# One attention pipeline inside another stage's slots: the transposes, the scores and the residual are issued in other places

## The chip, the cores and the metric

The kernel runs on one core of a Trainium2 chip (trn2). The metric is the device time of one execution in microseconds (us). Three timed runs of the kernel before gave a median of 1088.93 us, from 1087.58 to 1089.6 us.

## The reference

Two transformer layers run on x of shape (8, 512, 128), batch b = 0 to 7, in float32. The change lies in the attention of the first layer:

```
h = layernorm(x) * (1 + ca) + sa
q, k, v = split(h @ Wqkv + bqkv)
attn = softmax(q @ k.T / sqrt(128))      # one head, 512 x 512 for each b
x = x + ga * ((attn @ v) @ Wout + bout)
h = layernorm(x) * (1 + cb) + sb
x = x + gb * fp4_ffn(h)                  # activations and weights rounded to FP4, silu gate
```

The second layer (16 heads with a decaying bias, then a ternary feed-forward with GELU) follows and isn't touched.

## The kernel before, in words

Each engine's instruction stream is written out by hand and runs in its order; semaphores alone order the engines among each other. An engine whose next instruction waits holds back all that is behind it in its stream. `layer0` runs from about 32 us to a gate of all engines at 368.5 us, and puts two threads into one stream per engine.

**The main thread** is `attention0`, in blocks u = 0 to 49. Block u handles 128 query rows: g = u // 4 is the batch and a = u % 4 the row tile; u = 0 to 31 hold scores. A block has five slots, and `go(first, last)` runs some of them. Slots 0 to 3 run one step of `beside()` and one step of `side`; slot 4 runs `beside()` in even blocks alone. So two blocks hold nine steps of the second thread.

- `scores(u)` (TensorE, L434): the 128 x 512 scores into bank psS, once the exponential of u - 1 has read the bank.
- `softmax(u)`: the row maximum on VectorE (L481), the exponential on ScalarE (L520) into one of two E buffers.
- `turn_exp(u)` (TensorE, L441): four transposes of E. `keep_exp(u)` (ScalarE, L527) copies them to PT.
- For the batch before: `values` (L450, two of four tiles at a time), `keep_out` (L533), `project` (L457), `sums` (VectorE reciprocal, L486), `residual` (VectorE, L495), and the add to x on GpSimd (L556).

**`side`** is the projection of the batch after: norm and `xh` (ScalarE, L387, four instructions), transposes (L339), `hT` (L391), then q, k and v, each a matmul into the one bank psA (L343, L346, L350) and a ScalarE copy (L396, L401, L406).

**`beside()`** steps the thread of `ffn0`. At its full depth, from block 15 on, it does this for two row tiles in two blocks: nine quantising steps on VectorE (L576 to L602), one GpSimd product `hq` (L611), two groups of three transposes (`turn_tile`, L816) with two copies (L855), two output matmuls (L825). Spread over four blocks it also quantises the next input `xq` (L611, transposes L728, copy L749) and for each of four row tiles n does gate (L738), silu (ScalarE, L756), up (L741) and the product on VectorE (L766). The gate of tile n waits for silu n - 1, since there is one gate bank; up n waits for product n - 1. Its norm (`2xh`, L690) waits through `s_rows` for the add of L556. From step 166 (block 36) on, a third thread prepares the second layer's operands in the same slots; its first slot waits for the last add of L556.

The exponential and silu live in different tables of ScalarE; the compiler puts a table load ahead of an activation where the table changes along the stream. Copies and identities change none.

The order of the streams in blocks 16 to 19, read from the code (numbers are u for attention, n for the row tiles, b for batches; "|" parts the blocks):

```
TensorE  PV 3a, turn 16, score 17, T xq, gate 4, up 4, T hq 0 | gate 5, up 5, T hq 1, down 0,
         PV 3b, T xh 5, turn 17, score 18, gate 6, up 6, down 1 | gate 7, up 7, q, project 3,
         turn 18, score 19, k, T hq 2 | T hq 3, down 2, v, turn 19, score 20, down 3
ScalarE  exp 16, keep 16, xqT | silu 4, hqT, xh 5, exp 17, 2xh, silu 5, hqT, keep_out, hT, keep 17 |
         silu 6, exp 18, silu 7, q, keep 18 | hqT, k, exp 19, hqT, v, keep 19
```

Of the kernel before, what the change touches and what calls it, by code (L numbers as in the profile page):

```python
# [12 lines left out]
ALU = mybir.AluOpType  # L13
# [3 lines left out]
B, T, D = 8, 512, 128  # L17
# [15 lines left out]
def tiles(ap, n=NT):  # L33
    return ap.rearrange("p (t c) -> p t c", t=n)
# [10 lines left out]
def step(side, n=1):  # L45

    for _ in range(n):
        next(side, None)
# [95 lines left out]
def blank(n):  # L144
    for _ in range(n):
        yield
# [158 lines left out]
def attention0(c, t, sh, ahead):  # L305
# [3 lines left out]
    pe, dve, act, pool, sp, bank = c.pe, c.dve, c.act, c.pool, c.sp, c.bank  # L309
    SCALE = float(D) ** -0.5  # L310
    TOTAL = B * NT
# [6 lines left out]
    s_pv, s_out, s_rsum, s_proj, s_Y, s_add, s_bias = signals[20:27]  # L318
# [61 lines left out]
    def project_act(b):  # L380
        p = b % 2
        yield from blank(4)
        act.wait_ge(s_shift, b + 1)
        if b:
            act.wait_ge(s_xT, b)
        for i in range(NT):
            a = act.activation(xh[:, i * D:(i + 1) * D], sh.x(b)[:, i * D:(i + 1) * D], ACT.Identity, bias=shift[:, i:i + 1], scale=sh.rstd[:, i:i + 1])  # L387
        a.then_inc(s_xh, 1)
        yield from blank(3)
        act.wait_ge(s_xT, b + 1)  # L390
        act.activation(hT, psA, ACT.Identity, bias=sh.chan["sa0"][:, b:b + 1], scale=sh.chan["ca0"][:, b:b + 1]).then_inc(s_hT, 1)  # L391
        yield from blank(3)
        act.wait_ge(s_qmm, b + 1)
        if b >= 2:
            act.wait_ge(s_score, NT * (b - 1))
        act.activation(qT[p], psA, ACT.Identity, bias=bq[:, 0:1], scale=SCALE).then_inc(s_q, 1)  # L396
        yield from blank(2)
        act.wait_ge(s_kmm, b + 1)
        if b >= 2:
            act.wait_ge(s_score, NT * (b - 1))  # L400
        act.activation(kT[p], psA, ACT.Identity, bias=bq[:, 1:2]).then_inc(s_k, 1)  # L401
        yield from blank(2)
        act.wait_ge(s_vmm, b + 1)
        if b >= 2:
            act.wait_ge(s_pv, b - 1)
        act.activation(v_[p], psA, ACT.Copy).then_inc(s_v, 1)  # L406
        yield from blank(2)

    def blocks(make, beside):


        side = iter(())
        for u in range(ahead.blocks):
            g, a = divmod(u, NT)
            if a == 0:
                side = make(g + 1) if g + 1 < B else iter(())

            def go(first, last):
                for i in range(first, last):
                    if i < 4 or u % 2 == 0:  # L420
                        beside()
                    if i < 4:
                        step(side)
            yield u, g, a, go

    def on_pe(beside):
        def scores(u):
            g, a = divmod(u, NT)
            if u:
                pe.wait_ge(s_exp, u)  # L430
            if a == 0:
                pe.wait_ge(s_q, g + 1)
                pe.wait_ge(s_k, g + 1)
            pe.matmul(psS, qT[g % 2][:, a * P:(a + 1) * P], kT[g % 2], start=True, stop=True).then_inc(s_score, 1)  # L434

        def turn_exp(u):
            pe.wait_ge(s_exp, u + 1)
            if u:
                pe.wait_ge(s_keep, u)
            for k in range(NT):  # L440
                m = pe.transpose(psP[:, k * P:(k + 1) * P], E_[u % 2][:, k * P:(k + 1) * P], sh.ident)  # L441
            m.then_inc(s_turn, 1)

        def values(g, k):
            if k == 0:
                pe.wait_ge(s_keep, NT * (g + 1))
                pe.wait_ge(s_v, g + 1)
                if g:
                    pe.wait_ge(s_Y, g)
            m = pe.matmul(psO, v_[g % 2][:, k * P:(k + 1) * P], PT[g % 2][:, k * T:(k + 1) * T], start=k == 0, stop=k == NT - 1)  # L450
            if k == NT - 1:
                m.then_inc(s_pv, 1)

        def project(g):
            pe.wait_ge(s_out, g + 1)
            for a in range(NT):
                m = pe.matmul(psO[:, a * D:(a + 1) * D], oT[:, a * P:(a + 1) * P], wo, start=True, stop=True)  # L457
            m.then_inc(s_proj, 1)

        pe.wait_ge(s_w, 48)  # L460
        step(project_pe(0), STEPS)
        scores(0)
        for u, g, a, go in blocks(project_pe, beside):
            go(0, 2)
            if a < 2 and 1 <= g <= B:
                values(g - 1, 2 * a)
                values(g - 1, 2 * a + 1)
            if a == 2 and 1 <= g <= B:
                project(g - 1)
            go(2, 3)  # L470
            if u < TOTAL:
                turn_exp(u)
            if u + 1 < TOTAL:
                scores(u + 1)
            go(3, 5)

    def on_dve(beside):
        def softmax(u):
            n = u % (2 * NT)
            dve.wait_ge(s_score, u + 1)  # L480
            dve.tensor_reduce(nm[:, n:n + 1], psS, AX.X, ALU.max, negate=True).then_inc(s_max, 1)  # L481

        def sums(g):
            n = g % 2 * NT
            dve.wait_ge(s_exp, NT * (g + 1))
            dve.reciprocal(rsum[:, n:n + NT], ssum[:, n:n + NT]).then_inc(s_rsum, 1)  # L486

        def residual(g):
            dve.wait_ge(s_proj, g + 1)
            dve.wait_ge(s_rsum, g + 1)  # L490
            if g:
                dve.wait_ge(s_add, g)
            for a in range(NT):
                n = g % 2 * NT + a
                v = dve.scalar_tensor_tensor(Y[:, a * D:(a + 1) * D], psO[:, a * D:(a + 1) * D], rsum[:, n:n + 1], sh.row("ga0", g), ALU.mult, ALU.mult)  # L495
            v.then_inc(s_Y, 1)

        dve.wait_ge(s_w, 48)
        dve.tensor_scalar(bq[:, 0:1], bq[:, 0:1], SCALE, None, ALU.mult).then_inc(s_bq, 1)
        step(project_dve(0), STEPS)  # L500
        for u, g, a, go in blocks(project_dve, beside):
            if u < TOTAL:
                softmax(u)
            go(0, 1)
            if a == 0 and 1 <= g <= B:
                sums(g - 1)
            go(1, 4)
            if a == 2 and 1 <= g <= B:
                residual(g - 1)
            if u == 2:  # L510
                ahead.complete_dve()
            go(4, 5)

    def on_act(beside):
        def softmax(u):
            n = u % (2 * NT)
            act.wait_ge(s_max, u + 1)
            if u >= 2:
                act.wait_ge(s_turn, u - 1)
            act.activation(E_[u % 2], psS, ACT.Exp, bias=nm[:, n:n + 1], accum_out=ssum[:, n:n + 1]).then_inc(s_exp, 1)  # L520

        def keep_exp(u):
            g, a = divmod(u, NT)
            act.wait_ge(s_turn, u + 1)
            if a == 0 and g >= 2:
                act.wait_ge(s_pv, g - 1)
            act.activation(tiles(PT[g % 2])[:, :, a * P:(a + 1) * P], tiles(psP), ACT.Copy).then_inc(s_keep, 1)  # L527

        def keep_out(g):
            act.wait_ge(s_pv, g + 1)  # L530
            if g:
                act.wait_ge(s_proj, g)
            act.activation(oT, psO, ACT.Copy).then_inc(s_out, 1)  # L533

        act.wait_ge(s_w, 48)
        act.wait_ge(s_bq, 1)
        step(project_act(0), STEPS)
        for u, g, a, go in blocks(project_act, beside):
            go(0, 1)
            if u < TOTAL:  # L540
                softmax(u)
            go(1, 3)
            if a == 1 and 1 <= g <= B:
                keep_out(g - 1)
            go(3, 4)
            if u < TOTAL:
                keep_exp(u)
            go(4, 5)

    def on_pool(beside):  # L550
        step(project_pool(0), STEPS)
        for u, g, a, go in blocks(project_pool, beside):
            if a == 3 and 1 <= g <= B:
                pool.wait_ge(s_Y, g)
                pool.wait_ge(s_bias, g)
                pool.tensor_tensor(sh.x(g - 1), sh.x(g - 1), Y, ALU.add).then_inc(s_add, 1)  # L556
            go(0, 4)
            if a == 1 and g < B:

                pool.wait_ge(s_xh, g + 1)  # L560
                pool.tensor_tensor(tiles(sh.x(g)), tiles(sh.x(g)), over(sh.row("bg0", g), NT), ALU.add).then_inc(s_bias, 1)
            go(4, 5)
# [1679 lines left out]
```

## Time and profile before

| what | us |
|---|---|
| median of three timed runs | 1088.93 |
| the profiled execution, its own time | 1087.58 |
| its span | 1086.3 |
| TensorE busy in the span | 887.1 |
| VectorE busy | 752.3 |
| ScalarE busy | 656.3 |
| GpSimd busy | 405.9 |

PE is TensorE's matmuls, PEld its weight loads, DVE is VectorE, ACT is ScalarE and POOL is GpSimd. A timeline row gives the start in us from the start of the span, the time it took, the engine, the line of the kernel, the operation and its tiles, how many instructions were merged into the row, and in brackets the idle time of the engine before it with what ended that. Names of tiles are those of the memory used: the attention's q, k, v and PT lie in "ring", E in "raw", oT in "L", Y in "sq". A float32 matmul shows as two instructions.

### The profile page before, as it was taken

What the parts mean: (1) busy time and instruction counts of PE and PEld (TensorE: products, weight loads), DVE (VectorE), ACT (ScalarE), POOL (GpSimd) and SP (SyncE); (2) the same over time, 40 slices, a digit from 0 to 9 for tenths busy, and PEclk for the clock granted to TensorE, in tenths of its full rate; (3) what the DMA queues carried; (4) which work ended last, traced back from release to release, by engine and by line L of the source; (5) the groups of instructions that cost most, each with busy time, mean ns of one, the idle gap of its engine ahead of it and who ended that gap; (6) DMA issues with size and microseconds to landing.
All of it is one profiled execution on the core that took longest, in us unless ns stands there. A gap on an engine that the chain in (4) does not pass through costs nothing.

```text
span 1086.3 us, 25488 instructions
## 1 busy us (share of the span) xinstructions
PE 887.1 (82%) x9999; PEld 536.4 (49%) x9999; DVE 752.3 (69%) x1784; ACT 656.3 (60%) x1152; POOL 405.9 (37%) x664
## 2 busy tenths in 40 slices
PE   3578788877555669898998989899989868998987
PEld 1244445544343446565665656556555543544434
DVE  7365677688767477868778686877868646666653
ACT  4365778773523436575756567575656747776865
POOL 2123344544477454536454543646322310101000
PEclk7588999898785659999999999999999999999999
DMA  5000000000032426253342625334353100000000
GB/s 142 18 3 1 0 1 1 1 1 0 1 100 57 117 64 168 53 137 93 94 117 76 162 52 140 83 94 118 101 127 100 32 2 1 21 1 21 1 21 20
DMA packets 70698, 63.60 MB, mean 59 GB/s; under 512 B 30600, under 2 KB 62824, under 8 KB 70576
## 3 DMA queue, kind: packets, MB, share of 16 engines
q1 hardware_dynamic: 70064, 61.90, 21.5%
q8 instruction: 83, 1.36, 0.6%
q14 instruction: 39, 0.32, 0.1%
q10 hardware_dynamic: 512, 0.02, 0.0%
HBM read 34.02 MB, written 27.36 MB: 57 GB/s over the span
## 4 chain that ended last, share of the span: by engine, by line
PE 43%; DVE 11%; issue 4%; ACT 4%; POOL 1%; SPq 1%; DMA 1%; DVEq 0%; POOLq 0%; ACTq 0%
PE bank L2042 12%; PE bank L1623 7%; PE bank L1598 3%; PE bank L1563 3%; PE bank L1571 3%; PE bank L1579 2%; PE bank L1560 2%; PE bank L1553 2%; DVE bank L1706 1%; ACT 4g L2100 1%; PE bank L1631 1%; PE bank L1589 1%; DVE 4f L2136 1%; PE bank L1586 1%; DVE roots L1272 1%
## 5 line engine op out<-in xcount | busy, mean ns | idle before, releaser
L1784 ACT ACTIVATE ET<-bank 64x512 f32<-64x512 f32 x128 | 75.4, 589 | 102.1 <-PE bank L1589 101.2
L2123 DVE TENSOR_TENSOR act<-4f,act 128x512 f16<-128x512 f32 x96 | 66.4, 691 | 57.3 <-ACT act L2090 57.1
L1779 ACT ACTIVATE ET<-bank 128x768 f32<-128x768 f32 x128 | 103.1, 806 | 2.4
L1711 DVE TENSOR_TENSOR bank<-bank,WT 128x256 f32<-128x256 f32 x128 | 55.2, 431 | 51.0 <-PE bank L1579 50.9
L1706 DVE TENSOR_TENSOR bank<-bank,W 128x256 f32<-128x256 f32 x128 | 54.6, 427 | 51.1 <-PE bank L1553 51.1
L1716 DVE TENSOR_REDUCE mo<-bank 128x4 f32<-128x512 f32 x128 | 87.8, 686 | 3.1 <-PE bank L1563 2.9
L1623 PE MATMUL bank<-ET,vv 128*32 128x128 f32 (+2 forms) x1792 | 89.1, 323 | 0.8 <-DVE O L1741 0.8
L2090 ACT ACTIVATE act<-4f 128x512 f16<-128x512 f32 x96 | 60.4, 630 | 28.3 <-DVE 4f L2136 26.3
L1724 DVE TENSOR_REDUCE mo<-bank 128x3 f32<-128x384 f32 x128 | 70.0, 546 | 0.0
L1725 DVE TENSOR_REDUCE mo<-bank 128x3 f32<-128x384 f32 x128 | 69.9, 546 | 0.0
L1563 PE MATMUL bank<-maskq,identh 128*64 128x512 bf16 x256 | 63.4, 400 | 0.0
L2042 PE MATMUL bank<-act,std 128*128 128x512 f16 x256 | 58.1, 389 | 0.0
L2042 PE MATMUL bank<-act,cp 128*128 128x512 f16 x256 | 56.6, 379 | 0.0
L1560 PE MATMUL bank<-ring 128*64 128x128 f16 x256 | 28.3, 238 | 33.7 <-DVE bank L1706 33.7
L1623 PEld LDWEIGHTS bank<-ET,vv 128*32 128x32 f32 x1792 | 43.6, 109 | 23.8 <-issue 22.2
L1785 ACT ACTIVATE ET<-bank 64x256 f32<-64x256 f32 x128 | 48.4, 378 | 1.5
L766 DVE TENSOR_TENSOR h<-bank,g 128x352 f32<-128x352 f32 x32 | 16.5, 516 | 46.8 <-ACT g L756 40.8
L2111 ACT ACTIVATE 4f<-bank,roots 128x512 f32<-128x512 f32 x64 | 43.2, 676 | 7.0 <-PE bank L2042 6.9
L1589 PE MATMUL bank<-maskk,identh 128*64 128x256 bf16 x256 | 47.3, 274 | 0.0
L481 DVE TENSOR_REDUCE nm<-bank 128x1 f32<-128x512 f32 x32 | 21.9, 685 | 33.9 <-PE bank L434 33.8
L2160 POOL TENSOR_TENSOR X<-X,4Y 128x512 f32<-128x512 f32 x8 | 10.1, 1266 | 91.5 <-DVE 4Y L2149 91.5
L1377 POOL TENSOR_TENSOR M<-cp 128x192 f32<-128x192 f32 (+2 forms) x48 | 22.0, 458 | 58.6 <-ACT cp L1328 58.6
(377 smaller groups left out, 2564.9 us busy)
## 6 DMA issues: line engine op xcount, KB each, us to landing
ring<-scr_q SPq DMA_DIRECT2D x16, 324.0 KB
QO<-scr_q SPq DMA_DIRECT2D x16, 324.0 KB
ring<-scr_a SPq DMA_DIRECT2D x16, 252.0 KB
KA<-scr_a SPq DMA_DIRECT2D x16, 252.0 KB
ring<-scr_k SPq DMA_DIRECT2D x16, 168.0 KB
KB<-scr_k SPq DMA_DIRECT2D x16, 168.0 KB
scr_a<-dk SPq DMA_DIRECT2D x8, 288.0 KB, 2.6
X<-in_x SPq DMA_DIRECT2D x8, 256.0 KB, 5.0
```

The costliest lines, as they stand in the source:

```text
L1563: m = pe.matmul(tiles(psD[z, :]), sh.identh[:, z], over(maskq, NT), start=False, stop=True, skip_group_check=True)
L1589: m = pe.matmul(half(psDT[z, :], 0), sh.identh[:, z], over(maskk, NT), start=False, stop=True, skip_group_check=True)
L1623: m = pe.matmul(psO[r:r + 32, c0:c1], vv[b % NV][:, v0:v0 + 32], ET[n % NE][:, e0:e0 + c1 - c0], start=c0 == 0, stop=k == NT - 1, skip_gro ...
L1706: dve.tensor_tensor(half(psD, 1), half(psD, 1), over(W[:, h * HB:(h + 1) * HB], NT), ALU.mult).then_inc(s_wq, 1)
L1716: dve.tensor_reduce(tiles(mo[g % 2][:, x * NT * NT:(x + 1) * NT * NT])[:, :, NT - 1], tiles(psD), AX.X, ALU.max).then_inc(s_ra, 1)
L1724: dve.tensor_reduce(to[:, 12:15], tiles(psX[:, 0:3 * P], 3), AX.X, ALU.max).then_inc(s_rb, 1)
L1725: dve.tensor_reduce(to[:, 6:11:2], tiles(psX[:, 512:512 + 3 * P], 3), AX.X, ALU.max).then_inc(s_rc, 1)
L1779: act.activation(ET[n % NE][:, T:SEG * P], psXT[:, 0:NP * P], ACT.Exp).then_inc(s_expo, 1)
L1784: act.activation(to[0:HB, :], psDT[0:HB, :], ACT.Exp)
L2042: m = pe.matmul(to, l, r, start=n == 0, stop=n == len(todo) - 1)
L2090: act.activation(act_[s][layer % 2][0][:, o * T:(o + 1) * T], f32_[f % 3], ACT.Copy).then_inc(s_hi, 1)
L2123: dve.tensor_tensor(lo, f32_[f % 3], hi, ALU.subtract).then_inc(s_lo, 1)
```

## The change

Five things move; no instruction is added or removed by hand.

1. TensorE: `turn_exp(u)` moves from slot 3 of block u to the start of block u + 1. `scores(u + 1)` moves from slot 3 to the end of block u, behind slots 3 and 4.
2. ScalarE: the exponential moves ahead of slot 0; `keep_exp(u)` moves from slot 4 of block u behind slot 0 of block u + 1.
3. `values` moves from the tiles a = 0, 1 to a = 1, 2; `keep_out` and `project` each one block later (a = 2 and a = 3).
4. `residual` and the add of L556 move to a = 0 of the next group, that is two blocks and one block later; `sums` moves to a = 2.
5. ScalarE's q and k copies of `side` move one slot earlier, and v too, by one blank step less.

```
         act.activation(hT, psA, ...)
-        yield from blank(3)
+        yield from blank(2)
...
         act.activation(v_[p], psA, ACT.Copy).then_inc(s_v, 1)
-        yield from blank(2)
+        yield from blank(3)
...
     # on_pe
+            if 0 < u <= TOTAL:
+                turn_exp(u - 1)
             go(0, 2)
-            if a < 2 and 1 <= g <= B:
-                values(g - 1, 2 * a)
-                values(g - 1, 2 * a + 1)
-            if a == 2 and 1 <= g <= B:
+            if a in (1, 2) and 1 <= g <= B:
+                values(g - 1, 2 * a - 2)
+                values(g - 1, 2 * a - 1)
+            go(2, 3)
+            if a == 3 and 1 <= g <= B:
                 project(g - 1)
-            go(2, 3)
-            if u < TOTAL:
-                turn_exp(u)
+            go(3, 5)
             if u + 1 < TOTAL:
                 scores(u + 1)
-            go(3, 5)
...
     # on_dve
             go(0, 1)
-            if a == 0 and 1 <= g <= B:
-                sums(g - 1)
+            if a == 0 and 2 <= g <= B + 1:
+                residual(g - 2)
             go(1, 4)
             if a == 2 and 1 <= g <= B:
-                residual(g - 1)
+                sums(g - 1)
...
     # on_act
-            go(0, 1)
             if u < TOTAL:
                 softmax(u)
+            go(0, 1)
+            if 0 < u <= TOTAL:
+                keep_exp(u - 1)
             go(1, 3)
-            if a == 1 and 1 <= g <= B:
+            if a == 2 and 1 <= g <= B:
                 keep_out(g - 1)
-            go(3, 4)
-            if u < TOTAL:
-                keep_exp(u)
-            go(4, 5)
+            go(3, 5)
...
     # on_pool
-            if a == 3 and 1 <= g <= B:
-                pool.wait_ge(s_Y, g)
-                pool.wait_ge(s_bias, g)
-                pool.tensor_tensor(sh.x(g - 1), sh.x(g - 1), Y, ALU.add).then_inc(s_add, 1)
-            go(0, 4)
+            go(0, 1)
+            if a == 0 and 2 <= g <= B + 1:
+                pool.wait_ge(s_Y, g - 1)
+                pool.wait_ge(s_bias, g - 1)
+                pool.tensor_tensor(sh.x(g - 2), sh.x(g - 2), Y, ALU.add).then_inc(s_add, 1)
+            go(1, 4)
```

The streams of blocks 16 to 19 after the change:

```
TensorE  turn 15, T xq, gate 4, up 4, T hq 0, score 17 | turn 16, gate 5, up 5, T hq 1, down 0,
         PV 3a, T xh 5, gate 6, up 6, down 1, score 18 | turn 17, gate 7, up 7, q, PV 3b, k,
         T hq 2, score 19 | turn 18, T hq 3, down 2, v, project 3, down 3, score 20
ScalarE  exp 16, keep 15, xqT | exp 17, silu 4, hqT, xh 5, keep 16, 2xh, silu 5, hqT, hT |
         exp 18, silu 6, keep 17, q, silu 7, keep_out, k | exp 19, hqT, keep 18, v, hqT
```

## Rows read from the trace of the kernel before

**Rows 1.** The page of the whole kernel, its first line

```profile
span 1086.3 us, 25488 instructions
```

**Rows 2.** Busy us by stretch of PE, PEld, DVE, ACT, POOL; then granted clock

```profile
92.00:98.00 6.00, 5.85 (x16) 3.79 (x17) 1.82 (x4) 3.82 (x9) 2.46 (x2) 0.50 0.00 0
130.10:159.00 28.90, 23.80 (x113) 14.47 (x112) 21.99 (x62) 22.93 (x41) 12.16 (x11) 1.00 0.00 1
189.00:221.00 32.00, 26.98 (x114) 16.21 (x112) 23.68 (x63) 23.26 (x41) 13.72 (x12) 0.89 0.00 1
```

**Rows 3.** Groups by line on ScalarE, 20 to 300 us: busy, mean ns

```profile
L756 ACT ACT_TABLE_LOAD x15 | 19.2, 1283 | 0.3
...
L520 ACT ACT_TABLE_LOAD x14 | 18.0, 1283 | 0.3
```

**Rows 4.** The timeline of ScalarE at blocks 8 and 12: start us, us

```profile
84.62 0.69 ACT L520 ACTIVATE raw<-bank,nm 128x512 f32<-128x512 f32 x1 [0.94 <-DVE nm L481]
...
104.93 0.69 ACT L520 ACTIVATE raw<-bank,nm 128x512 f32<-128x512 f32 x1 [0.94 <-DVE nm L481]
```

**Rows 5.** The timeline of ScalarE, blocks 16 to 19: start us, us

```profile
130.14 0.69 ACT L520 ACTIVATE raw<-bank,nm 128x512 f32<-128x512 f32 x1 [1.57 <-DVE nm L481]
...
134.93 0.46 ACT L756 ACTIVATE g<-bank 128x352 f32<-128x352 f32 x1
...
137.13 1.65 ACT L387 ACTIVATE ring<-X,1shift,rstd 128x128 f32<-128x128 f32 x4 [0.16 <-POOL 1shift L377]
...
140.09 0.69 ACT L520 ACTIVATE raw<-bank,nm 128x512 f32<-128x512 f32 x1
...
142.42 1.28 ACT L756 ACT_TABLE_LOAD   x1
143.72 0.46 ACT L756 ACTIVATE g<-bank 128x352 f32<-128x352 f32 x1
...
146.06 0.49 ACT L756 ACTIVATE g<-bank 128x352 f32<-128x352 f32 x1
...
154.98 0.69 ACT L520 ACTIVATE raw<-bank,nm 128x512 f32<-128x512 f32 x1
```

**Rows 6.** The timeline of VectorE, blocks 16 to 32: start us, us

```profile
129.42 0.68 DVE L481 TENSOR_REDUCE nm<-bank 128x1 f32<-128x512 f32 x1
...
136.55 0.68 DVE L481 TENSOR_REDUCE nm<-bank 128x1 f32<-128x512 f32 x1
...
152.35 1.12 DVE L495 SCALAR_TENSOR_TENSOR sq<-bank,rsum,rows 128x128 f32<-128x128 f32 x4
...
158.28 0.68 DVE L481 TENSOR_REDUCE nm<-bank 128x1 f32<-128x512 f32 x1
...
188.18 0.68 DVE L481 TENSOR_REDUCE nm<-bank 128x1 f32<-128x512 f32 x1
...
219.74 0.68 DVE L481 TENSOR_REDUCE nm<-bank 128x1 f32<-128x512 f32 x1
...
247.39 0.52 DVE L596 TENSOR_SCALAR qb_w<-qb_w 128x704 f32<-128x704 f32 x1
```

**Rows 7.** The timeline of TensorE, blocks 16 to 18: start us, us

```profile
131.46 1.02 PE L434 MATMUL bank<-ring 128*128 128x512 f32 x2
...
135.90 0.55 PE L816 MATMUL bank<-ident,hq 128*128 128x128 f32 x3 [0.77 <-POOL hq L611]
...
144.23 0.86 PE L738 MATMUL bank<-wgT,xqT 128*128 128x352 f32 x2 [0.93 <-ACT g L756]
144.93 0.79 PE L741 MATMUL bank<-wuT,xqT 128*128 128x352 f32 x2
145.56 0.83 PE L825 MATMUL bank<-wdT,hqT 128*128 128x128 f32 x6
```

**Rows 8.** The timeline of GpSimd, blocks 16 to 19: start us, us

```profile
134.46 1.38 POOL L611 TENSOR_TENSOR hq<-qb_u,qb_scale 128x704 f32<-128x704 f32 x1 [2.18 <-DVE qb_u L602]
...
153.55 1.27 POOL L556 TENSOR_TENSOR X<-X,sq 128x512 f32<-128x512 f32 x1 [2.94 <-DVE sq L495]
```

## The prediction, made before the changed kernel ran

> **What bounds the kernel now.** I read the page first: a span of 1086.3 us [rows 1]. The change touches only the first layer's attention, so the next view is the table by stretch. It shows that in the groups of four blocks where both threads run, no engine is full: in 28.9 us TensorE is busy 23.8, VectorE 22.0, ScalarE 22.9 [rows 2]. No engine's work is the bound there; the bound is the order in which the engines wait for each other, so I went on to the timelines, engine by engine, and laid them beside the streams written out above. Everything ends in one gate at 368.5 us, and the feed-forward's steps are tied to the blocks, so each microsecond that a block starts later is a microsecond of the kernel. The starts of the row maxima of u = 16, 20, 24 and 28 give the length of a group: 28.86, 29.90 and 31.56 us [rows 6].
>
> Two things to see in ScalarE's timeline. Silu 4 runs at 134.93, before exp 17 at 140.09; silu 5 starts at 143.72 and silu 6 at 146.06, only 2.34 later, with no exponential between them [rows 5]. And each change of table costs a load of 1.28 us: 15 + 14 of them [rows 3].
>
> **What the change takes away.** Counting changes of table along the stream for all blocks gives 29 before (as the rows have it) and 21 after. A full group goes from six to four, since exp 17 no longer stands between silu 4 and 5, nor exp 18 between silu 6 and 7. That is 8 x 1.28 = 10.3 us of ScalarE, of which 2 x 1.28 per full group lies in the walk below. The Trainium skill (ScalarE: Activation LUTs, "What ACT_TABLE_LOAD costs") gives about 2.66 us for a switch with its drain, an estimate of 21.3 us for eight; here the activation starts 1.30 after the load does (142.42, 143.72 [rows 5]), so the trace does not agree with the larger figure.
>
> **What it adds: the walk through blocks 16 to 19.** No new kind of work appears. Durations are those of the rows; for those that have no row of their own I take the nearest in size as an estimate: 0.5 and 0.4 for ScalarE's copies (the exponential of 512 columns is 0.69, silu 0.46 [rows 5], less the overlap of neighbours) and 0.9 for the q, k, v and project matmuls (a score is 1.02 [rows 7], 0.87 where the next overlaps it). I start at max 16 at 129.42 as in the trace and follow the new streams.
>
> *Block 16.* VectorE now does residual 2 (1.12) here in place of the reciprocal of `sums` (0.1): what follows is 1.0 late. It was feeding `hq` on GpSimd, which started at 134.46 and took 1.38 [rows 8]; now 135.4 to 136.8. GpSimd's add, 1.27 [rows 8], now sits between xq and hq and ends about 134.3, before hq's input is there: it costs nothing. Score 17 used to run at 131.46, ahead of all this [rows 7]. Now it stands behind gate 4, up 4 and T hq 0 (which started at 135.90 [rows 7], right after hq): T hq 136.85, score 17 137.2 to 138.2. Max 17 starts at 138.25 (136.55 before [rows 6]), exp 17 at 138.95.
>
> *Block 17.* Behind exp 17 (0.8 with its read of the sum) come a load 1.30, silu 4 0.4, hqT 0.4, xh 1.65, keep 0.5, 2xh 1.65: silu 5 starts at 145.7. Before it was 143.72. So +2.0, with one load already saved.
>
> *From silu 5 to silu 6.* Here is the main loss. Before, silu 6 stood ahead of exp 18 and needed only gate 6. Now exp 18 is ahead of silu 6, and score 18 is behind gate 6, up 6 and down 1, of which gate 6 waits for silu 5. One after another: silu 5 0.50, gate 0.70, up 0.63, down 0.67 (the distances of the starts, and 0.83 less the overlap [rows 7]), score 1.02, max 0.72, exp 0.88 with the read, load 1.30, with hand-overs of 0.03 to 0.05: 6.55 where the trace had 2.34. Silu 6 starts at 152.3, +6.2.
>
> *From silu 6 to exp 19.* Silu 6 0.5, gate 7 and up 7 1.4, the q matmul 0.9, `values` 1.75 (two products of a score's size, 0.87 each), k 0.87, T hq 0.36, score 19 1.02, max 19 0.72: exp 19 starts at 159.8 against 154.98 [rows 5], +4.8. The load ahead of exp 19 is hidden in that wait, and one load is gone.
>
> *Block 19.* Exp 19 is now first, so hqT comes after it: exp 0.9, hqT 0.5, T hq 0.36, down 0.67, v 0.9, project 0.9, and the last down waits for the second hqT, which stands behind the v copy; then score 20. Exp 19 to max 20 is 6.2; before it was 3.3. Max 20 starts at 166.0 against 158.28: **+7.7 us for a full group**, which repeats, as VectorE is then waiting for score 20 as it was for score 16. Groups 16, 20 and 24 are full: 3 x 7.7 = 23.1.
>
> *The other groups,* walked in the same way. Blocks 0 to 7: the loop exp, score, max, exp loses the transposes from between exp and score, and exp no longer waits behind xh; against that the scores now stand behind the transposes of xh, q and k. I find -0.8 for blocks 0 to 3 and +1.3 for 4 to 7: +0.5 at block 8 (84.62 before [rows 4]). Blocks 8 to 11: residual 0 (1.12) and its add (1.27) now stand directly ahead of the norm that waits for x, max 9 is behind that on VectorE, and exp 9, 2xh and xh behind it on ScalarE: +2.4. Blocks 12 to 15 (from 104.93 [rows 4] to 130.14 [rows 5]): residual 1 and its add go ahead of xq 0, 3.2 late, and exp 14 and 15 get the silu loop: +3.5. Blocks 28 to 31 (219.74 to 247.39 for the first quantising step after them [rows 6]) have no projection; residual +1.0 and silu 5 to silu 6 +4.2, less a hidden load: +4.7. From block 32 on only the last residual is left, 1.1 later in a dense stretch of VectorE: +1.0. Sum: 0.5 + 2.4 + 3.5 + 23.1 + 4.7 + 1.0 = **+35.2 us**.
>
> **TensorE's clock.** The clock went to 1.2 GHz (0.50) in 92 to 98 us [rows 2], after TensorE had waited for xh, and in part of the group of block 24 (0.89 on average [rows 2]); that group took 31.56, 1.7 more than the 29.90 before it [rows 6]. In the walk TensorE stands still 3 us or so twice in each full group (for xqT, and for silu 6). I take one more spell at the lower clock in each of the groups 12, 16 and 20: 3 x 1.7 = 5, bounds 0 and two spells in each of five groups, 17, less the one there is: 15. The Trainium skill (TensorE: Matmul & The Clock Gate, "HAM oscillation") warns of loops in which each wait ends in a cold start; by it the upper bound would be nearer.
>
> Sum against the profiled execution's own time: 1087.58 + 35.2 + 5 = 1127.8. The walk takes each wait as exact, and where several orders meet some lateness is absorbed by slack I don't see; I take 2 off. The profiled time is 1.35 below the median of the runs, which is less than what I can resolve. Prediction 1126 us.
>
> **The rivals.**
> - *Faster: the table loads are the bound.* If ScalarE sets the length of a full group, two loads fewer per group are what counts: 1087.6 - 10.3 = 1077.3. For it: from xh at 137.13 to silu 6 at 146.06 seven of ScalarE's instructions and two loads follow each other closely [rows 5]. Against: ScalarE is busy 22.9 of 28.9 [rows 2] and the new order puts a score's round trip in front of silu 6. It decides if score 18 ends before the silus' work on ScalarE does; in the walk it ends 2 us after ScalarE has run dry. By the Trainium skill (ScalarE: Activation LUTs, "Table sets: the hidden batching unit") work of one table should be done together, which is what this order does. 0.12.
> - *No change:* VectorE's 22 us and the waits hide it. VectorE has 7 us of slack per group, but exactly the waits that I lengthen are its idle time. About 1088. 0.04.
> - *A smaller loss:* only the loop from silu 5 to 6 costs (4.2 in each of four groups and half in block 12), and block 19 catches up: 4.5 x 4.2 = 19, 1106. For it: half of my +7.7 is made in places where several waits end close together. 0.19.
> - *A larger loss:* the clock stays at 1.2 GHz through much of the full groups. TensorE has about 15 us per group in the chain of the walk; half of it at half speed is +7.5 in each of four groups, less the 5 above: 1151. 0.08.
> - The forecast, 1126, own range 1113 to 1142: 0.57.
>
> A measurement of this kernel can't tell less than 0.2% (2.2 us) from no change. Faster 0.12, same 0.04, slower 0.84. The range reaches down over the smaller loss and up over part of the larger: 1096 to 1147.
>
> **What would show it.** 21 table loads in place of 29, silu 4 and 5 without one between. Silu 5 to silu 6 about 6.5 us in each full group (2.34 before), silu 6 behind an exponential. Max 17 about 8.8 after max 16 (7.13 before). Max 16 to max 20 about 36.6 (28.86). ScalarE's busy time 10 us less, VectorE's the same. TensorE's clock lower on average between 100 and 250 us. The second layer as long as before. It would be wrong if gate 6, up 6 and down 1 were done before exp 17's round ends, so that score 18 were early; or if the groups before block 16 gained from the shorter loop of exponentials more than I find.

## The result, and the profile after

The changed kernel takes 1132.75 us (median of four runs, 1128.18 to 1135.46) against 1088.26 for the kernel before on the same chip (1086.38 to 1089.6): a ratio of 1.0406, 95% interval 1.0384 to 1.0426. The forecast of 1126 us was 0.6% below it. The sign was right, and so were most of the waits that the walk named in a full group. One term was much too small, that of TensorE's clock, and a part of the change that the prediction gave no term, the earlier copies of q, k and v, hid part of that. The profiled execution took 1133.09 us.

The first lines of its page, which answer to [rows 1] and to the table of before:

```profile
span 1131.8 us, 25480 instructions
...
PE 899.8 (80%) x9999; PEld 547.3 (48%) x9999; DVE 753.2 (67%) x1784; ACT 645.6 (57%) x1144; POOL 407.5 (36%) x664
```

ScalarE lost eight table loads: eight instructions fewer and 10.7 us less busy time (656.3 before). VectorE and GpSimd did the same work. TensorE did the same work too and was busy 12.7 us longer (887.1 before): more of it ran at the lower clock, as the rows below show.

The groups by line on ScalarE, 20 to 350 us, answer to [rows 3], 29 loads there and 21 here:

```profile
L756 ACT ACT_TABLE_LOAD x11 | 14.1, 1283 | 0.2
...
L520 ACT ACT_TABLE_LOAD x10 | 12.8, 1283 | 0.2
```

VectorE's timeline, the maxima of blocks 16 to 20 and the first work behind the gate of all engines:

```profile
133.80 0.69 DVE L481 TENSOR_REDUCE nm<-bank 128x1 f32<-128x512 f32 x1
...
144.07 0.69 DVE L481 TENSOR_REDUCE nm<-bank 128x1 f32<-128x512 f32 x1 [1.65 <-PE bank L434]
...
156.26 0.69 DVE L481 TENSOR_REDUCE nm<-bank 128x1 f32<-128x512 f32 x1 [3.25 <-PE bank L434]
...
167.44 0.69 DVE L481 TENSOR_REDUCE nm<-bank 128x1 f32<-128x512 f32 x1 [1.09 <-PE bank L434]
...
174.54 0.69 DVE L481 TENSOR_REDUCE nm<-bank 128x1 f32<-128x512 f32 x1 [2.29 <-PE bank L434]
...
413.99 2.19 DVE L1752 MEMSET ET<- 64x256 f32 x8 [2.54 <-DVEq L74]
```

The group of block 16 is now 174.54 - 133.80 = 40.7 us long, where it was 28.86 [rows 6]. The maxima of blocks 20, 24 and 28 start at 174.54, 218.62 and 259.97, so the next groups take 44.1 and 41.4. The same row behind the gate stood at 369.50 before: +44.5 us at the gate, and what follows is as long as it was within 1 us (717.8 for 716.8). Where the 44.5 arose: 4.4 by block 16 (129.42 to 133.80), 35.9 in the three full groups (126.2 for 90.3), 4.2 from block 28 to the gate.

The windows of the full groups, then two pieces of the first of them (busy PE, PEld, DVE, ACT, POOL, and the granted clock), against 1.00 and 0.89 in [rows 2]:

```profile
133.80:174.50 40.70, 28.84 (x110) 17.40 (x111) 22.60 (x61) 20.35 (x38) 11.95 (x11) 0.83 0.00 1
174.50:218.60 44.10, 31.54 (x114) 19.36 (x113) 23.48 (x61) 20.35 (x38) 13.56 (x12) 0.77 0.00 0
218.60:260.00 41.40, 28.84 (x115) 17.67 (x114) 23.51 (x62) 20.35 (x38) 13.58 (x12) 0.84 0.00 1
...
134.00:144.00 10.00, 6.10 (x15) 3.22 (x16) 8.34 (x31) 1.86 (x4) 6.52 (x7) 0.66 0.00 0
144.00:156.00 12.00, 9.07 (x38) 5.83 (x37) 3.82 (x7) 9.23 (x18) 4.05 (x4) 0.86 0.01 1
```

No engine became full. VectorE is busy as before (22.6), ScalarE less (20.35 for 22.9), and the group is 12 us longer. That is how a chain across engines looks in a table of busy times: every share falls.

Now the chain itself. ScalarE's timeline from exponential 17 to exponential 19, the counterpart of [rows 5]:

```profile
144.79 0.69 ACT L520 ACTIVATE raw<-bank,nm 128x512 f32<-128x512 f32 x1 [6.39 <-DVE nm L481]
...
145.59 1.28 ACT L756 ACT_TABLE_LOAD   x1
146.88 0.46 ACT L756 ACTIVATE g<-bank 128x352 f32<-128x352 f32 x1
...
151.17 0.45 ACT L756 ACTIVATE g<-bank 128x352 f32<-128x352 f32 x1
...
154.34 1.28 ACT L520 ACT_TABLE_LOAD   x1
156.99 0.69 ACT L520 ACTIVATE raw<-bank,nm 128x512 f32<-128x512 f32 x1 [1.36 <-DVE nm L481]
...
159.07 0.46 ACT L756 ACTIVATE g<-bank 128x352 f32<-128x352 f32 x1
...
168.25 0.69 ACT L520 ACTIVATE raw<-bank,nm 128x512 f32<-128x512 f32 x1
```

ScalarE stands still for 6.39 us for max 17, and silu 4, whose gate has been there since about 140, waits behind exponential 17. Silu 5 to silu 6 is 7.90 us with an exponential between them (2.34 before). TensorE's timeline of the same blocks, the counterpart of [rows 7]:

```profile
136.71 1.05 PE L728 MATMUL bank<-ident,xq 128*128 128x128 f32 x4 [4.16 <-POOL xq L611]
138.45 1.54 PE L738 MATMUL bank<-wgT,xqT 128*128 128x352 f32 x2 [0.69 <-ACT xqT L749]
...
141.67 0.90 PE L816 MATMUL bank<-ident,hq 128*128 128x128 f32 x3 [0.50 <-POOL hq L611]
142.36 1.67 PE L434 MATMUL bank<-ring 128*128 128x512 f32 x2
...
147.40 1.54 PE L738 MATMUL bank<-wgT,xqT 128*128 128x352 f32 x2 [2.93 <-ACT g L756]
148.73 1.38 PE L741 MATMUL bank<-wuT,xqT 128*128 128x352 f32 x2
...
153.34 0.76 PE L738 MATMUL bank<-wgT,xqT 128*128 128x352 f32 x2
...
159.59 0.86 PE L738 MATMUL bank<-wgT,xqT 128*128 128x352 f32 x2 [2.93 <-ACT g L756]
...
161.10 1.92 PE L343 MATMUL bank<-ring,roots 128*128 128x512 f32 x2
162.81 2.54 PE L450 MATMUL bank<-ring 128*128 128x512 f32 x4
```

A gate of 0.86 or 0.76 us is at 2.4 GHz, one of 1.54 at 1.2 GHz. Score 17 (1.67 for 1.02), gate 5 and the q matmul (1.92 for 1.02) lie on the chain, and all ran at the lower clock or partly so. Gate 4 was slow too but cost nothing: behind up 4 TensorE still waited 0.50 us for hq.

### The profile page after: what moved, and what is told of

It reads as the page before. It is cut to its first block, busy times and chain, and to the rows that moved or that the text cites. A ratio compares the mean times of both kernels' runs of the same rounds, so it can differ in the third digit from the quotient of the medians.

```text
span 1131.8 us, 25480 instructions
## 1 busy us (share of the span) xinstructions
PE 899.8 (80%) x9999; PEld 547.3 (48%) x9999; DVE 753.2 (67%) x1784; ACT 645.6 (57%) x1144; POOL 407.5 (36%) x664
## 3 DMA queue, kind: packets, MB, share of 16 engines
q8 instruction: 83, 1.36, 0.5%
## 4 chain that ended last, share of the span: by engine, by line
PE 41%; DVE 10%; issue 4%; ACT 4%; POOL 1%; SPq 1%; DMA 1%; DVEq 0%; POOLq 0%; ACTq 0%
PE bank L2042 11%; PE bank L1623 6%; PE bank L1598 3%; PE bank L1563 2%; PE bank L1571 2%; PE bank L1579 2%; PE bank L1560 2%; PE bank L1553 2%; DVE bank L1706 1%; ACT 4g L2100 1%; PE bank L1631 1%; PE bank L1589 1%; DVE 4f L2136 1%; PE bank L1586 1%; DVE roots L1272 1%
## 5 line engine op out<-in xcount | busy, mean ns | idle before, releaser
L738 PE MATMUL bank<-wgT,xqT 128*128 128x352 f32 x64 | 35.8, 651 | 32.8 <-ACT g L756 27.3
L520 ACT ACTIVATE raw<-bank,nm 128x512 f32<-128x512 f32 x32 | 22.0, 687 | 65.4 <-DVE nm L481 65.4
```

## The experiments

Twelve kernels ran. "Before" is the kernel before, timed on the same chip beside each batch: 1088.04 us in the first (the four kernels below "after"), 1089.36 in the second (the next four, on another chip), 1086.51 in the third. Differences in the text are between medians, except for the two smallest, +4 and -3 us, which are the ratio applied to before (the medians give +3 and -2). The table gives the result of each with its interval; the last two columns are from the profiled execution, maxima 16 to 20 as the length of the first full group.

| kernel | median us | ratio to before (95%) | first full group | at block 16 |
|---|---|---|---|---|
| before | 1088.26 | 1 | 28.9 | 129.4 |
| after | 1132.75 | 1.0406 (1.0384 to 1.0426) | 40.7 | 133.8 |
| after, scores early | 1116.35 | 1.028 (1.0232 to 1.0328) | 37.3 | 135.3 |
| after, exponential behind slot 0 | 1106.79 | 1.0181 (1.0147 to 1.0216) | 32.5 | 135.6 |
| before, only the tail moved | 1099.36 | 1.0107 (1.0074 to 1.0141) | 30.4 | 137.9 |
| after, with filler matmuls | 1125.16 | 1.0331 (1.0289 to 1.0374) | 40.1 | 133.6 |
| before, only exponential first | 1109.38 | 1.0186 (1.0153 to 1.0219) | 32.7 | 134.8 |
| before, only scores late | 1092.39 | 1.0039 (1.0019 to 1.0058) | 29.4 | 127.5 |
| before, only turn late | 1087.31 | 0.997 (0.9951 to 0.9989) | 31.5 | 126.9 |
| after, both undone | 1099.93 | 1.0092 (1.0064 to 1.012) | 31.1 | 135.2 |
| before, exponential first and scores late | 1144.51 | 1.0516 (1.0491 to 1.0542) | 38.4 | 142.7 |
| after, value copies old | 1140.19 | 1.049 (1.0466 to 1.0514) | 38.9 | 137.8 |
| before, turn late to block 15 | 1087.36 | 1.0003 (0.9986 to 1.0021) | 31.5 | 126.8 |
| before, turn and scores late to 15 | 1090.0 | 1.0036 (1.0021 to 1.0051) | 29.8 | 128.1 |

### Undo one part of the change

Scores early, on the kernel after:

```
+            if u + 1 < TOTAL:
+                scores(u + 1)
             go(3, 5)
-            if u + 1 < TOTAL:
-                scores(u + 1)
```

> The changed kernel with scores(u + 1) alone put back ahead of slots 3 and 4; the exponential stays first on ScalarE, the transposes and the residual stay late. My theory (most of the loss is that a score now stands behind gate, up, down and T hq, while silu 6 stands behind the exponential of that score): score 18 runs ahead of gate 6, silu 5 to silu 6 falls from 7.9 us to 4.5 or less, max 16 to max 17 from 10.3 to about 7, and the kernel comes back to between 1075 and 1095 us; the table loads stay 21. Rival one (the late residual and add in front of the norm and of xq): the time stays above 1115 us. Rival two (the lower clock of TensorE by itself): also above 1115, since nothing fills TensorE.

Missed: 1116.35, far above the 1095 expected, and just where both rivals put it. 16 of the 44 us go, so the late scores are not the main cause by themselves. ScalarE's timeline of this kernel shows why:

```profile
144.51 0.69 ACT L520 ACTIVATE raw<-bank,nm 128x512 f32<-128x512 f32 x1 [5.03 <-DVE nm L481]
...
154.10 1.28 ACT L520 ACT_TABLE_LOAD   x1
155.39 0.69 ACT L520 ACTIVATE raw<-bank,nm 128x512 f32<-128x512 f32 x1
...
156.19 1.28 ACT L756 ACT_TABLE_LOAD   x1
157.48 0.46 ACT L756 ACTIVATE g<-bank 128x352 f32<-128x352 f32 x1
```

Score 17 is done early, but VectorE takes max 17 only at the head of its own block 17, at 143.79. So exponential 17, at the head of ScalarE's block, still waits 5.03 us, with silu 4 behind it. And both loads around exponential 18 now lie in the open. The two rivals, the tail and the clock, have runs of their own below.

The exponential behind slot 0 again, ahead of the copy of E, which stays where it is; on the kernel after, the scores staying late:

```
+            go(0, 1)
             if u < TOTAL:
                 softmax(u)
-            go(0, 1)
```

> The changed kernel with the exponential and keep_exp on ScalarE behind slot 0, so that silu 4 is ahead of exp 17 and silu 6 ahead of exp 18 again; the scores stay late. 29 table loads. My theory (the loss needs both, a late score and silu 6 behind its exponential): silu 5 to silu 6 falls to about 2.5 us, but exp 18 and exp 19 stay late by the score; about half of the loss goes, 1100 to 1118 us. Rival (what counts is ScalarE's busy time and its loads): eight more loads make it slower than the changed kernel, 1143 us.

As expected: 1106.79, so 26 of the 44 us go with this one move, although eight loads come back. Silu 5 to silu 6 takes 1.41 us (151.84 to 153.25).

Both undone, the two diffs above together, which leaves the late turn, the moved tail and the earlier q, k and v copies:

> The changed kernel with both undone: scores early and the exponential behind slot 0. What is left of the change is the late transposes, the moved tail (values to residual) and the early q, k, v copies. If the losses are those of e3 (the tail, 11 us) less the gain of the late transposes, then 1093 to 1100 us, 29 table loads. Rival (the two orders and the rest add up otherwise, the early q, k, v copies cost too): above 1103 us.

As expected, at the upper edge: 1099.93. With both undone 33 of the 44 us are gone, and what is left is about what the tail costs alone (below).

### Do one part alone

On the kernel before, the exponential ahead of slot 0 and nothing else:

```
-            go(0, 1)
             if u < TOTAL:
                 softmax(u)
+            go(0, 1)
             go(1, 3)
```

> The kernel before with one move: the exponential ahead of slot 0 on ScalarE. After the two partial undoings, my revised theory is that the exponential ahead of the silu is the main cause, since it ties silu 4 and silu 6 to the row maximum, which VectorE reaches only at the start of its block: silu 4 moves from 5.5 to 10 or 11 us after max 16, full groups from 30 to 34 or 35 us, the kernel to 1104 to 1115 us with 21 table loads. Rival (only the late scores make the early exponential cost; the loads saved pay): at most 1088 us, down to 1078.

As expected: +20 us. ScalarE in blocks 17 and 18 of this kernel, and TensorE's score 18:

```profile
142.66 0.69 ACT L520 ACTIVATE raw<-bank,nm 128x512 f32<-128x512 f32 x1 [3.65 <-DVE nm L481]
...
144.75 0.46 ACT L756 ACTIVATE g<-bank 128x352 f32<-128x352 f32 x1
...
156.32 0.46 ACT L756 ACTIVATE g<-bank 128x352 f32<-128x352 f32 x1
```

```profile
151.84 1.02 PE L434 MATMUL bank<-ring 128*128 128x512 f32 x2
```

Silu 4 starts 9.95 us after max 16 where it started 5.51 after it in the kernel before, and TensorE waits 3.43 us for it with gate 5.

Only the scores late:

```
+            go(3, 5)
             if u + 1 < TOTAL:
                 scores(u + 1)
-            go(3, 5)
```

> The kernel before with one move: scores(u + 1) behind slots 3 and 4, the transposes staying in slot 3. Revised theory: score 17 waits for hq, max 17 starts 8 to 9 us after max 16 in place of 7.1, but silus stay ahead of exponentials: 1 to 2 us per full group, the kernel 1090 to 1100 us. Rival (the first theory, that the place of the scores is what costs): 1105 us or more.

Only the turn and its copy one block later, the exponential staying behind slot 0:

```
+            if 0 < u <= TOTAL:
+                turn_exp(u - 1)
             go(0, 2)
...
-            if u < TOTAL:
-                turn_exp(u)
...
             if u < TOTAL:
                 softmax(u)
+            if 0 < u <= TOTAL:
+                keep_exp(u - 1)
...
-            go(3, 4)
-            if u < TOTAL:
-                keep_exp(u)
-            go(4, 5)
+            go(3, 5)
```

> The kernel before with one move: turn_exp(u) at the start of block u + 1 and keep_exp(u) behind slot 0 of block u + 1. It takes 0.5 us of transposes (1.1 at the lower clock) out of the loop exponential, score, maximum, exponential. Theory: only blocks 0 to 12 have that loop as their bound, a gain of 2 to 4 us, the rest as before: 1083 to 1088 us. Rival (the late copy holds values and so the tail back): 1092 us or more.

Both as expected, +4 and -3 us (1092.39 and 1087.31). Only the tail (values, copy, projection, sums, residual and add, which are points 3 and 4 of the change; the diff's hunks for them are taken over whole, of which the ones for `values` and `residual` are):

```
-            if a < 2 and 1 <= g <= B:
-                values(g - 1, 2 * a)
-                values(g - 1, 2 * a + 1)
+            if a in (1, 2) and 1 <= g <= B:
+                values(g - 1, 2 * a - 2)
+                values(g - 1, 2 * a - 1)
...
+            if a == 0 and 2 <= g <= B + 1:
+                residual(g - 2)
             go(1, 4)
-            if a == 2 and 1 <= g <= B:
-                residual(g - 1)
```

> The kernel before with values, keep_out, project, sums, residual and the add moved as in the change, everything else left. My theory: VectorE feeds hq 1.0 us later in each full group, which the rest of the group mostly hides, and residual and add come ahead of the norm in block 8 and of xq in block 12: 2.4 + 3 us; in all 3 to 10 us over before, 1091 to 1098 us. Rival (the tail is the main cause): 1110 us or more.

1099.36, one microsecond above the range: +11 us. In the profile 8.4 of them are there by block 16 (137.86 for 129.42) and 2.6 arise in the three full groups, so the tail is not what makes these long.

So four of the five parts alone give +20, +4, -3 and +11, 32 in all, where the whole change gives 44. That left about 12 us that none of the four has alone. The fifth, the copies of q, k and v, was not run on the kernel before; it was undone in the kernel after (below).

### The two suspects together

The diffs of "only the exponential first" and "only the scores late" together, on the kernel before:

> The kernel before with two parts of the change together: the exponential ahead of slot 0 on ScalarE, and scores(u+1) behind slots 3 and 4 on TensorE. Alone they cost 20 us and 4 us. If the two are independent: 1109 + 4 = 1113 us (1110 to 1116). If they multiply each other (the exponential at the head of ScalarE's queue waits for scores that come late, and the silus, and with them the gates, wait behind it): more than 1118 us, most of the 12 us by which the whole change exceeds the sum of its parts, so about 1125 us, with full groups of 38 us and more and a granted clock under 0.90 in them.

The kernel before with these two moves alone takes 1144.51 us: +58, where the two alone add up to 24, and more than the whole change costs. The additive rival falls. The expected 1125 was too low by 20. The gate comes 57.4 us later than before: 13.2 arise by block 16, 32.9 in the three full groups, 11.3 behind them, where the two alone add up to 3.5, 14.7 and 6.0. What follows looks at the first full group alone. TensorE's timeline there:

```profile
153.91 1.54 PE L738 MATMUL bank<-wgT,xqT 128*128 128x352 f32 x2 [3.37 <-ACT g L756]
155.25 1.38 PE L741 MATMUL bank<-wuT,xqT 128*128 128x352 f32 x2
156.42 0.84 PE L816 MATMUL bank<-ident,hq 128*128 128x128 f32 x3
157.06 1.48 PE L825 MATMUL bank<-wdT,hqT 128*128 128x128 f32 x6
158.34 2.20 PE L450 MATMUL bank<-ring 128*128 128x512 f32 x4
160.38 0.60 PE L339 MATMUL bank<-ident,ring 128*128 128x128 f32 x4
...
163.11 1.02 PE L434 MATMUL bank<-ring 128*128 128x512 f32 x2
```

Gate 5 waits 3.37 us for silu 4, then five steps run at 1.2 GHz, 153.91 to 160.38. The same steps at 2.4 GHz take 0.70 + 0.63 + 0.36 + 0.67 + 1.75 = 4.1 us (the distances and sizes used in the prediction's walk), so 2.4 us are lost here to the clock in one stretch. With the exponential first alone there is such a stretch too, so it isn't what sets the pair apart. The place of score 18 is: there it started at 151.84, 17.0 us after max 16 and ahead of gate 6; here it starts at 163.11, 20.5 us after max 16 (142.66) and behind gate 6, up 6 and down 1, and so behind all of the slow stretch and behind silu 5. Exponential 18 waits for it, and silu 6 stands behind exponential 18: silu 4 to silu 6 takes 13.6 us (153.40 to 166.99) for 11.6 (144.75 to 156.32). The next gate waits 3.37 us again, for 2.12 there. TensorE was busy 911.3 us in this kernel, 24 more than before with the same work, where the two moves alone have 888.5 and 886.9; the granted clock of the three full groups was 0.87, 0.84 and 0.80, with the exponential first alone 0.95, 0.90 and 0.95. How much of the 34 us of interaction is longer waiting and how much the lower clock wasn't separated.

Since the whole change contains this pair and costs only 44, its other parts give back about 14 us in its presence, though two of them, the late turn and the tail, cost 8 alone. The third was tried, the copies of q, k and v put back in the kernel after:

```
-        yield from blank(2)
+        yield from blank(3)
         act.wait_ge(s_qmm, b + 1)
...
-        yield from blank(3)
+        yield from blank(2)
```

> The kernel after with only the blank steps of ScalarE's copies of q, k and v put back. The theory holds this part at nothing within a microsecond or two: 1130 to 1134 us. A rival, that the copies' new place is what sets back the scores of the first block of a group, expects 1125 us or less.

Missed on the far side of both theories: 1140.19, 7.4 us more than the whole change (9 by the ratios, whose intervals are apart). The earlier copies, to which the prediction gave no term, are worth 7 us or more of gain in the whole change. In the profiles 4.1 of them are there by block 12, where max 12 starts at 107.45 against 103.33; 2.9 are lost in the full groups, 123.3 us in sum against 126.2, and 5.3 are gained behind them.

### The clock

Matmuls of 128 columns that nothing reads were added to the kernel after, in two places where TensorE waits in a full group:

```
         yield from blank(13)
+        turn("rows")
+        for i in range(20):
+            pe.matmul(psT[:, i % NT * P:(i % NT + 1) * P], sh.ident, sh.ident, ...)
         pe.wait_ge(s_xq, b + 1)
-        turn("rows")
...
                 turn_exp(u - 1)
+            if a == 1 and 12 < u < 28:
+                pe.wait_ge(s_v, g + 1)
+                for i in range(16):
+                    pe.matmul(psA[...], sh.ident, sh.ident, ...)
```

> The changed kernel with filler matmuls of 128 columns on TensorE: 20 into the transposes' bank ahead of each wait for xq, 16 into the projection's bank after the first transposes of blocks 13, 17, 21 and 25, where TensorE stands still 3 to 4 us. Nothing is read from them. Theory (part of the loss beyond the walk, about 4 us in a full group, is the lower clock after those waits): granted clock in the full groups back to 0.95 or more from 0.77 to 0.84, full groups 37 to 38 us in place of 41 to 44, the kernel 1118 to 1126 us. Rival (the clock costs nothing, since the chain goes over the other engines): 1131 us or more, as the fillers also delay what is behind them.

The time came as expected, 1125.16, 7.6 us less than after (4.3 at the gate between the two profiles). The groups did not: 40.1, 41.0 and 41.0 us where 37 to 38 were expected, nor the granted clock, 0.91 to 0.92 where 0.95 was. The windows of the three, and TensorE's timeline:

```profile
133.60:173.70 40.10, 32.52 (x171) 23.16 (x171) 22.60 (x62) 20.33 (x38) 11.95 (x11) 0.91 0.00 1
173.70:214.70 41.00, 34.19 (x187) 24.83 (x186) 23.50 (x62) 20.33 (x38) 13.57 (x12) 0.92 0.00 1
214.70:255.60 40.90, 34.09 (x186) 24.73 (x185) 23.44 (x61) 20.33 (x38) 13.56 (x12) 0.92 0.00 1
```

```profile
132.75 4.07 PE L731 MATMUL bank<-ident 128*128 128x128 f32 x35
...
137.94 0.86 PE L744 MATMUL bank<-wgT,xqT 128*128 128x352 f32 x2 [0.69 <-ACT xqT L755]
...
142.10 1.91 PE L434 MATMUL bank<-ring 128*128 128x512 f32 x2
...
144.66 3.90 PE L469 MATMUL bank<-ident 128*128 128x128 f32 x32
148.39 0.76 PE L744 MATMUL bank<-wgT,xqT 128*128 128x352 f32 x2
...
158.98 1.54 PE L744 MATMUL bank<-wgT,xqT 128*128 128x352 f32 x2 [2.93 <-ACT g L762]
```

Gates 4 and 5 are fast again (0.86 and 0.76 for 1.54), but score 17 between the two fillers still ran at the lower clock (1.91), and the second filler ends only at 148.39, 1.0 us after gate 5 could have started (silu 4 started at 146.86, and in the kernel after gate 5 follows it by 0.52). And gate 7, which no filler stands before, took 1.54 us here for 0.86 in the kernel after: the low spell had only moved. So the fillers gave back part of the clock's cost, and took some of it themselves.

### Can a part be kept?

The late turn alone was 0.3% faster. It gained 2.5 us by block 16 and made the full groups longer, 93.3 us in sum for 90.3. A natural thing to try is to keep it for blocks 0 to 15, without and with late scores:

```
+    LATE = 16
...
+            if 0 < u <= LATE:
+                turn_exp(u - 1)
             go(0, 2)
...
-            if u < TOTAL:
+            if LATE <= u < TOTAL:
                 turn_exp(u)
...
```

The copy of E on ScalarE is split at block 16 in the same way, and the second kernel also issues `scores(u + 1)` behind slots 3 and 4 for u below 16.

> The kernel before with the late turn (transposes of block u-1 at the start of block u, its copy behind the exponential) for blocks 0 to 15 alone, the old order from block 16 on. With the late turn in every block the first 16 blocks took 2.5 us less and the full groups behind them 1.5 to 3 us more. If the two are independent, this keeps the first and drops the second: 1085 us (1083 to 1087), ratio 0.997. If blocks 16 on take back what the start gave: 1087 to 1089 us.

> As the last one, with scores(u+1) behind slots 3 and 4 too, for blocks 0 to 15 alone. With late scores in every block the first 16 blocks took 1.9 us less and the full groups behind them more. If the two gains add: 1083 us (1081 to 1086). If they are the same gain, which a shorter wait for the first layer's rows sets: 1085 to 1087 us. Slower than before (over 1090 us) if the late score meets the silus of blocks 12 to 15.

Neither gained: 1.0003 and 1.0036. In the first of them the start is indeed 2.7 us earlier at block 16 (126.75 for 129.42), but the first full group takes 31.5 in place of 28.9 all the same, with the old order in it. TensorE's row in block 16 shows the wait:

```profile
128.78 2.97 PE L452 MATMUL bank<-ring 128*128 128x512 f32 x4 [2.52 <-ACT ring L531]
```

`values` stands still 2.52 us for the copy of E 15, which is the late one and stands behind exponential 16, and then runs in part at the lower clock (2.97 us for 1.98 before). Score 17 starts at 132.40, 0.9 us later than before (131.46), though the block began 2.7 earlier. The whole change moves `values` one block later, out of this wait. That may be one reason why its parts don't add up, but no kernel had these two moves alone. In the second kernel the start is 1.3 us earlier and the expected sum of the two gains (1083 us) failed by 7. So the best version measured is the late turn in all blocks, at 0.997 (0.9951 to 0.9989), a gain of 3 us that is barely outside what can be told from nothing.

## Why the prediction was right, and where it was too small

- *Table loads:* 29 to 21, ScalarE 10.7 us less busy. Right, as was the judgement that this would not shorten anything.
- *Block 16:* max 17 comes 10.27 us after max 16, 8.8 in the walk. hq was 0.4 later than walked: the add on GpSimd, which the walk held at nothing, took 1.84 us for 1.27, and a small VectorE instruction ahead of hq's input that ran beside it (L366) took 0.83 for 0.17. The other 1.0 is the clock, T hq 0 and score 17 at 0.69 and 1.67 us by their distance and length for 0.36 and 1.02.
- *Max 17 to silu 5:* 7.10, walked 7.45. Right.
- *Silu 5 to silu 6:* 7.90, walked 6.55. The walk let gate 6 start straight after silu 5. It started 2.17 after silu 5's start, since gate 5 and up 5 at the lower clock (1.54 and 1.38) had pushed `values` and the transposes of xh back in front of it.
- *Silu 6 to exponential 19:* 9.18, walked 7.5. The q matmul and `values` took 1.92 and 2.54 us.
- *Exponential 19 to max 20:* 6.29, walked 6.2.
- *The full group:* 40.7 for the walked 36.6. Of the 4.1 too little, about 3.7 are steps that ran at 1.2 GHz on the chain. **The mis-sized term is TensorE's clock.** The prediction put in 1.7 us for one spell in each of the groups 12, 16 and 20, so 3.4 in the full groups; the chain had three spells in the first full group alone, and the granted clock of the three was 0.83, 0.77 and 0.84. The three full groups grew by 35.9 us, for 23.1 walked. The remainder, 12.8, is even above the prediction's upper bound, since its 17 us were two spells in each of five groups, and three groups' share of that is 10.2. That it is the clock was followed step by step in the first full group alone, and is an inference for the other two.
- *Blocks 0 to 15:* a gain of 1.8 us at max 8 (82.08 for 83.89), predicted a loss of 0.5; blocks 8 to 11 cost 0.9 (predicted 2.4) and blocks 12 to 15 cost 5.3 (30.5 for 25.2; predicted 3.5 and one spell of 1.7). In all +4.4 at block 16, where the forecast had 6.4 + 1.7 = 8.1. What was missing is the copies of q, k and v, to which the prediction gave no term. In the kernel with the copies put back max 8 starts at 84.49, +0.6; blocks 8 to 11 cost 2.6, blocks 12 to 15 cost 5.2, and max 16 starts 8.4 us late (137.82). So the walk of these blocks was good, but for a change without point 5.
- *From block 28 on:* +4.2, predicted 5.7 (for blocks 28 to 31 the terms 1.0 + 4.2 less a load of 1.28 give 3.9, where the sum has 4.7). With the copies put back it is +9.6, so this closeness too rests on the missing term.
- *Unseen slack of 2 us:* there was none to see in the full groups.
- *Luck:* the full groups cost 9.4 us more than forecast (35.9 for 23.1 + 3.4), the blocks ahead of them 3.7 less and those behind 1.5 less. Without the earlier copies the kernel takes 1140.19 us, 14 above the forecast.
- *The rivals:* "loads are the bound" falls with the first line of the page of after. "No change" and the smaller loss fall by the groups. The larger loss by the clock, 1151, named the cause of what was missing, with too large a size.
- *Which part does it:* the prediction put the main loss in exponential 18 standing ahead of silu 6 and score 18 behind gate 6, that is in the two moves together. The runs bear this out, in a stronger form than it was put: alone 20 and 4 us, together 58. But the exponential first costs 20 us even with early scores, since silu 4 then stands behind exponential 17; the expectation for the early scores (1095 us at most) had left that out.

The Trainium skill (ScalarE: Activation LUTs, "Table sets: the hidden batching unit") would have work of one table done together. The kernel with the exponential first does so (the same 21 loads as the changed one, ACT x1144 on both pages) and is 20 us slower: in this kernel the measurement goes against the rule, because what was gathered stood behind a wait. For the clock, the Trainium skill (TensorE: Matmul & The Clock Gate, "HAM oscillation") warns of loops in which waits end in a cold start. The 0.77 to 0.84 of the full groups agree with it, though not every wait here ended so: gate 7 followed 2.93 us of idle time at the full clock.

## What to carry to other kernels

In streams that run in order, what counts of a move is what then stands behind the moved instruction's wait: an activation that needs a round trip over two other engines doesn't belong ahead of one whose input is there, even if that saves table loads. Two moves of one loop can't be costed apart when one delays a result and the other puts its user at the head of a queue; price the pair. A walk at full clock came out short where TensorE waited again and again: walk such a stretch a second time with the matmuls behind the waits at their half-clock durations, and take the two as bounds. And give every point of a change a term of its own: the one left out here was worth 7 us, and its error hid another.

## What the runs showed of the hardware

- The granted clock after a wait isn't told by the length of that wait. In the kernel after, gates 5 and 7 both followed 2.93 us of idle time: one took 1.54 us, the other 0.86. In the kernel with only the exponential first, gate 5 came after 3.43 us and took 0.86, and the clock fell only behind it (up 5 1.21, down 0 1.49 us for 0.83); with the scores late as well, after 3.37 us, it took 1.54. What lay before them differs: in the kernel after TensorE was busy 6.10 of the 10 us from 134 to 144 and 9.07 of the 12 us from 144 to 156.
- Beside an add on GpSimd (L556) that took 1.84 us in place of 1.27, a VectorE instruction on 128x4 (L366) took 0.83 us in place of 0.17. It is so in block 16 of the kernel after and of those with the scores early and with the exponential behind slot 0, and not in the kernel before, where the add comes elsewhere.
- Matmuls of 128 columns whose results nobody reads raised the granted clock, from 0.83, 0.77 and 0.84 to 0.91, 0.92 and 0.92 in the same three groups.
- A table load cost 1.28 us and the next activation followed 1.29 to 1.30 us after its start; ahead of a wait it cost nothing on the chain (load 154.34, exponential 18 at 156.99 after 1.36 us of idle time), between two ready activations the whole of it.
